# A software pipeline of 16 items, with its loop and both of its ends in other orders

**Profile.** How to read it: one execution, slowest core, us unless ns; L and a number is a source line. 1 busy time by engine, 2 the same in 40 slices (tenths; PEclk the granted TensorE clock), 3 DMA queues, 4 the chain that set the end, 5 groups by cost and what they waited for, 6 DMA issues and landing times. The chain is left out here.

```text
span 1290.1 us, 28149 instructions
## 1 busy us (share of the span) xinstructions
PE 1226.8 (95%) x9740; PEld 992.3 (77%) x9740; DVE 870.9 (68%) x3382; ACT 775.1 (60%) x2658; POOL 329.7 (26%) x750
## 2 busy tenths in 40 slices
PE   5899899999999999999999999999999999999877
PEld 3567778877887888788788788878878887788755
DVE  4674658676786767677676767767676776746464
ACT  2456477565666757566675756567575656655523
POOL 2111431412223141222314131231413115121150
PEclk9999999999999999999999999999999999999999
DMA  7541001010010101001010100001010100000000
GB/s 243 206 178 42 5 2 50 6 42 13 8 45 0 49 4 42 11 8 45 0 49 4 49 4 25 28 0 49 4 49 4 41 13 34 5 6 1 10 1 13
DMA packets 28620, 44.67 MB, mean 35 GB/s; under 512 B 4716, under 2 KB 20620, under 8 KB 28056
## 3 DMA queue, kind: packets, MB, share of 16 engines
q1 hardware_dynamic: 26264, 31.42, 7.2%
q0 software_dynamic: 2304, 12.58, 2.7%
HBM read 37.64 MB, written 6.35 MB: 34 GB/s over the span
## 5 line engine op out<-in xcount | busy, mean ns | idle before, releaser
L938 ACT ACTIVATE A<-A,small_ 128x128 f32<-128x128 f32 x640 | 247.3, 393 | 40.9 <-DVE small_ L1175 40.9
L930 ACT ACTIVATE A<-psum 128x512 f32<-128x512 f32 (+2 forms) x231 | 157.1, 695 | 152.2 <-PE psum L568 79.4
L568 PE MATMUL psum<-cst,A 128*128 128x128 f32 x888 | 131.7, 280 | 23.2 <-DVE A L1185 9.3
L568 PEld LDWEIGHTS psum<-cst,A 128*128 128x128 f32 x888 | 100.3, 142 | 51.9 <-issue 21.6
L938 ACT ACTIVATION_READ_ACCUMULATOR A<-A,small_ 128x1 f32 x640 | 123.4, 193 | 0.0
L1494 POOL TENSOR_SCALAR small_<-small_ 128x1 f32<-128x1 f32 x96 | 19.5, 203 | 383.5 <-DVE small_ L1189 227.1
L1185 DVE TENSOR_TENSOR A<-A,small_ 128x1024 f32<-128x1024 f32 x80 | 98.2, 1227 | 2.7
L938 ACT ACTIVATE sa_p<-sa_p,small_ 128x128 f32<-128x128 f32 x248 | 95.7, 392 | 3.2 <-DVE small_ L1175 3.2
L1175 DVE CUSTOM_DVE_ANT_0 A<-psum,bias 128x128 f32<-128x128 f32 x264 | 58.3, 286 | 52.4 <-PE psum L759 52.4
L1521 POOL DMA_INDIRECT A<-kv_rows,near_at x15 | 17.4, 1160 | 290.3 <-DMA kv_rows<-A 240.8
L1366 DVE SCALAR_TENSOR_TENSOR A<-psum,half_cw,A 128x127 f32<-128x127 f32 (+2 forms) x270 | 70.7, 340 | 28.1 <-ACT A L1062 28.1
(11 more groups left out here) (310 smaller groups left out, 2900.1 us busy)
## 6 DMA issues: line engine op xcount, KB each, us to landing
kv_rows<-A SPq DMA_DIRECT2D x16, 256.0 KB
IN<-in_tokT SPq DMA_DIRECT2D x15, 256.0 KB, 2.7
A<-bias_rows SPq DMA_DIRECT2D x1, 2048.0 KB, 9.4
Wsakv<-in_wsa_kv SPq DMA_DIRECT2D x1, 2048.0 KB, 11.7
Wcakv<-in_wca_kv SPq DMA_DIRECT2D x1, 2048.0 KB, 12.1
ctx_end<-in_tokT SPq DMA_DIRECT2D x16, 128.0 KB, 2.2
out<-x_out SPq DMA_DIRECT2D x16, 128.0 KB, 1.7
IN<-in_ctx SPq DMA_DIRECT2D x15, 128.0 KB, 2.0
```

The source lines that it names most:

```text
L568: mm = pe.transpose(out[:, c * P:(c + 1) * P], src[:, c * P:(c + 1) * P], ident)
L930: return act.activation(out, in_, ACT.Copy)
L938: ins = act.activation(p[:, h * T:(h + 1) * T], p[:, h * T:(h + 1) * T], ACT.Exp, scale=-1.0, bias=sm(part, "nm", w * HU + h, w * HU + h + 1),
```

**Old kernel.**

| | before |
|---|---|
| time, median of 3 runs | 1293.77 us (1291.35 to 1294.54) |
| the profiled execution's own time | 1291.94 us |
| its span | 1290.1 us |
| TensorE (PE) busy | 1226.8 us, 95% of the span |
| VectorE (DVE) busy | 870.9 us, 68% |
| ScalarE (ACT) busy | 775.1 us, 60% |
| GpSimd (POOL) busy | 329.7 us, 26% |
| mean granted TensorE clock | 0.99 |

**Computes.**

```python
def reference(x, ctx_1024, itok, mask, ...):      # x, ctx: (16, 128, 256)
    # L0: windowed attention, 16 heads of 16, one key/value head; gate, RMS norm, centring
    x = _L0_xattn_ref(x, ctx, ctx, Wq, bq, ...)
    # L1: each token attends to the context rows within 1 of its index (gather of 3 rows)
    x = _L1_xattn_ref(x, ctx, itok, gamma_q, gamma_kv, Wq, Wk, Wv, Wo)
    # L2: attention with a relative bias, 16 heads of 64, twice:
    x = attention(x, x, ...) + x          # "sa"
    x = attention(x, context, ...) + x    # "ca"
    # L3: a Mamba-2 block ("m"), then cross attention with 8 heads of 32 ("c3")
    x = _L3_xattn_ref(x, ctx, mask, ...)
    return x
```

**Patch.** The order of the stages in the loop is changed on all four engines, and so are the written-out orders of both ends. No stage, no semaphore wait, no buffer and no instruction within a stage is changed, and `SPARE` stays as it was.

```diff
@@ -117,25 +117,25 @@
 
 
 ORDER = {
-    "PE": "3134143124321343213142413112414432143421413212421414",
-    "Activation": "343414324314142131213413123142321422414",
-    "DVE": "1241231411444324133434134214442214142141113214",
-    "Pool": "4124112443112",
+    "PE": "3143124314323143241312413114214432143421421312421414",
+    "Activation": "434324314314412131312413123142231422414",
+    "DVE": "4123121411444342314334314214442241214141112314",
+    "Pool": "4242113441112",
 }
 
 
 HEAD = {
-    "PE": "ooboobooobooboobobobobooobooooobooobebbebaeaaaebaebecaededdadadaedeacceccdcdecedeccdcecegigfhifgifghgihfgifihghfiigifffigfhfigfigihihfhfhifi",
-    "Activation": "oooobobobobobobobbobabeeaaebeedaaedaecdaaddeccceddccecdccefgfgifghgfifihfigihgiifghifgighfhihfhfi",
-    "DVE": "ooobbooobobbboooooooooobooooobooaebebabebeabebeabddadaadedaedcdceceeccceeecedihifhigfiiffhfgfigfggfgfhifffihfihfiihfiiifgih",
-    "Pool": "oooooobbbbaaebedaecedxedfhfiffhgiiiih",
+    "PE": "obooobooobooooboboboobboooboooboooobebebabeaaaebaebeaceedcddadadeadacecdcecdecedeccdcecegigfhifgifhighgfigifhgfihigifffigfhfigfihgihfihfhifi",
+    "Activation": "oooooboobbobbobbobobaebeaaebeecadcaedeadaaddcceeddccecdccefggfifghifghiffigihigfighifgihgfhihfhfi",
+    "DVE": "ooboboooobbbooboooooooooboooobooeabebabeeabebbeabddaadaddaecddececececceeedceihhififiighffffgigfggfhfigfffihfhifihfiiigihfi",
+    "Pool": "oobobooobbaabedaeecedxedhfiffifigihih",
 }
 
 TAIL = {
-    "PE": "bdbadadbdadbddddcbdabcdabcdacdabdcbaabcdbadafcgagggcagcagacffiegfefgefigfgefieifiefieeeieeeiifeieeihhjjhjhhjhjhjhhjjjhhjhjjhjhjhj",
-    "Activation": "baabadddbddadbdadcabdcbacdbbbcdacgacggcacafgegffefgeigefgefiefiifefieiieieiehhjjhjhjhhjjhjhjhjhjhj",
-    "DVE": "dbaddadcddcadaabadbcadbdabdabddcdaacacdgbagagcagggcfgaeeffeeeffefgieieeieeeieiieefehijhjhhhjhjjhjhjhjhhjhjjjhhjjhjhj",
-    "Pool": "aadcdcdbdadagfgceegeehijhjhhjj",
+    "PE": "bdbadadbdabdcdbdddbadcbadcdacbdcadbaabcdbdacafgaggcgcagcagafifegefgfefigfgifefieiefieeeieeeifieieeihhjjhjhhjhjhjhhjjjhhjhjjhjhjhj",
+    "Activation": "ababaddbdbdaddcaddabdcbcabdbcbdcacgagcgcaafegfgefgfegiefgiefifeifeiefiieieiehhjjhjhjhhjjhjhjhjhjhj",
+    "DVE": "ddaccdadbddaabadabdcadbbadbdcdaddaaccadgbgacagagcaegggfeffeeeffgefieieieeeeieieiefehijhjhhhjhjjhjhjhjhhjhjjjhhjjhjhj",
+    "Pool": "dacdbaddcdaagecgefgeeihjhjhhjj",
 }
```

**After the run.** About level: a run takes 0.47% less time than it did.

| | before | after |
|---|---|---|
| time, median | 1293.86 us (4 runs, 1291.35 to 1294.54) | 1286.07 us (4 runs, 1284.53 to 1287.15) |
| span of the profiled execution | 1290.1 us | 1284.0 us |
| opening: to the loop's first kv0 | 230.38 us | 236.04 us |
| the loop's 11 passes | 823.37 us | 814.63 us |
| its first pass | 77.66 us | 74.29 us |

The ratio of the times is 0.9953, with a 95% interval of 0.9935 to 0.9970: faster by 0.3 to 0.65%. (The quotient of the two medians, 0.9940, lies inside the interval.) The rows from opening to closing are cut at the first matmul of kv0, once in each pass, in the two profiled executions. The loop gives 8.7 us, the closing 3.1 us, and the opening takes 5.7 us back.

What follows compares the result with a forecast made beforehand. The prediction took TensorE to bound the kernel in the loop. From 1293.8 us it took off 2.8 us for the wait ahead of sa_m and 1 us for both ends, giving 1290.2 us, range 1284 to 1297.5.

Steps and rivals of the forecast that it cites:

- TensorE bounds the loop, so only its idle time can come back: Loop, 700 to 800 us: TensorE busy 99.44 of 100 us, same matmuls remain, so only idle time can be given back.
- The idle time is 0.56 us in a pass, 6.2 us in 11: TensorE in one loop pass: two waits, 0.31 us ahead of back0 and 0.25 us ahead of sa_m.
- The wait of 0.25 us ahead of sa_m: Loop: TensorE's wait for ScalarE's move of sa_p1's result from PSUM should go, saving 2.8 us in 11 passes.
- just fits into the 1.7 us behind sa_p0: Loop: the move of a half should just fit while center0 and c3_s run between sa_p0 and sa_p1, 1.7 us.
- The 0.31 us ahead of back0 stay: Loop: TensorE's wait for VectorE ahead of back0's transposes, 0.31 us in a pass, was expected to stay with the order there.
- Both ends together give 1 us, within 4 us: Opening and closing: mostly latencies of the last item or loads, so 1 us saved, uncertain by 4 us either way.

**Why the time fell, and where the prediction was right and wrong.**

**The main cause.** The time fell from 1293.86 to 1286.07 us (ratio 0.9953, 0.9935 to 0.9970) mainly because GpSimd's order in the loop changed. With that one line changed alone, the loop fell from 823.4 to 815.9 us in the profile, against 814.6 us in the full change, and the kernel took 1288.9 us, 3.6 us less than the kernel before in the same session (1292.5 us). With the new order on the other three engines and GpSimd's as before, it took 1291.5 us, the same as before within the interval. With the new order on all four engines and both ends as before it took 1286.2 us. GpSimd's line thus gives 3.6 of 6.3 us by these medians, and nearly all of the loop's gain by the profiles; its eight runs spread from 1284.5 to 1294.0 us, and the profiled one was among the shorter (1285.6 us), so the share is known only roughly.

**How GpSimd's order came to matter.** GpSimd is busy only 26% of the time, but two things in its order held up hat3, TensorE's stage that transposes the normalised input of the last cross attention.
- In every pass: the stage base_ca, an addition over a whole tile (L1574), ran just when VectorE normalised the input of hat3 (L1193). The normalisation took 0.81 us, and 0.41 us with the addition moved ahead of the gather; by that move alone a steady pass fell from 74.52 to 74.11 us, and the kernel took 1289.1 us (ratio to before 0.9970, 0.9954 to 0.9986). With the addition put back into the kernel after, it took 0.81 us again, a pass rose from 74.03 to 74.39 us, and the kernel took 1290.7 us, against 1286.1. The Trainium skill, in "SBUF — State Buffer", section "SBUF: two separate sides", says that of a GpSimd instruction and a VectorE one in a mode that uses both of its ports, the one that starts first holds a shared pair of ports for its whole length, and the other blocks. The trace agrees in the direction, though the normalisation ended only 0.16 us after the addition's record and needs 0.41 us itself, so it did not wait for the end of that record; which mode the normalisation runs in, no run shows.
- In the first pass: the reciprocal root for the Mamba block's norm (L1608) stood behind the gather of context rows, which waited for its rows, and VectorE waited 1.18 us for it. Together with the addition this left TensorE idle for 1.73 us; then the granted clock was at 0.50, the lower of its two levels, from 286 to 288 us, and 32 matmuls (L782) took 3.42 us where the kernel with the addition moved took 1.97. That kernel kept a wait of 1.58 us at the same place, and its clock stayed at 1.00; so the clock's fall followed the longer wait here, but that the wait caused it is not shown. In the new order the gather stands behind this root and behind hat3's (L1495).

GpSimd before, in the first pass; VectorE's result of the Mamba block, waiting; then TensorE behind its idle time, and that stretch (engines PE, PEld, DVE, ACT, POOL, then the clock):

```profile
279.88 1.12 POOL L1521 DMA_INDIRECT A<-kv_rows,near_at  x1 [26.01 <-DMA kv_rows<-A]
281.01 0.41 POOL L1540 COPY cn<-cn 128x256 f32<-128x256 f32 x1
281.39 0.58 POOL L1608 TENSOR_TENSOR small_<-small_,neg_half 128x1 f32<-128x1 f32 x1
```

```profile
282.09 0.49 DVE L1408 SCALAR_TENSOR_TENSOR x<-psum,small_,x 128x256 f32<-128x256 f32 x1 [1.18 <-POOL small_ L1608]
```

```profile
285.60 0.60 PE L568 MATMUL psum<-cst,A 128*128 128x128 f32 x2 [1.73 <-DVE A L1193]
286.13 3.42 PE L782 MATMUL psum<-A 128*64 128x128 f32 x32
```

```profile
286.00:288.00 2.00, 2.00 (x19) 1.87 (x20) 1.97 (x14) 1.76 (x8) 0.30 (x1) 0.50 0.00 0
```

The same with the addition moved ahead of the gather:

```profile
284.92 0.44 PE L568 MATMUL psum<-cst,A 128*128 128x128 f32 x2 [1.58 <-DVE A L1193]
285.29 1.97 PE L782 MATMUL psum<-A 128*64 128x128 f32 x32
```

```profile
286.00:288.00 2.00, 2.00 (x31) 1.83 (x28) 1.97 (x9) 2.00 (x11) 0.00 (x0) 1.00 0.00 0
```

**The sum, as the runs divide it.** Of the loop's 8.74 us, 4.08 us are ten steady passes without the collision (74.57 to 74.16 us on average, by the addition alone), 1.29 us are what the rest of the order adds to these passes, and 3.37 us lie in the first pass (77.66 to 74.29 us): 1.76 us by the addition's move, with the clock staying up, and 1.61 us by the rest, which GpSimd's order alone also brings (first pass 74.27 us). Each of these is the difference of one profiled execution of each kernel.

**The prediction, step by step.**
- *TensorE bounds the loop, so only its idle time can come back.* Right in the main: 7.9 us of waits went. But the loop gave 8.7 us, more than its idle time: in the first pass, matmuls had also run at the lower clock behind the long wait.
- *The idle time is 0.56 us in a pass, 6.2 us in 11.* The size was off: the waits came to 7.9 us, mainly since one pass, read from 700 to 785 us, stood for all eleven and the first has 1.73 us instead of 0.31.
- *The wait of 0.25 us ahead of sa_m (the "sa" probabilities times the values) goes, worth 2.8 us.* The wait went, but its price was mis-sized: with the three engines changed alone, and the wait gone, a steady pass fell by 0.14 us (74.52 to 74.38), 1.5 us in 11.
- *sa_p1 (the transposes of the second half of these probabilities) just fits into the 1.7 us behind sa_p0, those of the first.* No wait appeared. But the reason given was half of it: in the kernel before, VectorE divided the second half's probabilities only at 742.54 us, after sa_p1's new place, and in the new order it fits together with VectorE's, which divides them at 738.48 us. No run moves TensorE's stage alone.
- *The 0.31 us ahead of back0 stay, because the order ahead of it stays.* This is the step that failed. The wait was ahead of hat3, not back0; it was read by its line, which all transposes share. And the order that set it was GpSimd's, which the prediction left unread. It went, and was the larger part of the gain: with the addition moved alone, ten steady passes took 4.08 us less, of the 8.74 us that the whole change takes off the loop.
- *Both ends together give 1 us, within 4 us.* They gave nothing that the runs resolve: with the loop's order alone the kernel took 1286.22 us, with both ends as well 1286.07 us. In the profiles the two ends worked against each other. The new closing was shorter (233.33 to 235.62 us in three kernels, the old one 236.39 to 238.95 us in five), by 3.0 us on average. The new opening was longer (235.12 and 236.04 us, the old one 229.44 to 232.76 us in six), by 4.7 us on average, of which the first pass of the loop gives 1.4 us back (74.29 against 75.74 us with the same loop order behind the old opening).

So the direction and the range held (1290.2 us, 1284 to 1297.5, against 1286.07 us), but in good part by luck: the wait that the prediction meant to remove gave about 1.5 of the 2.8 us forecast, and most of the gain came from a wait that it took to be fixed.

**What stays open.** No run shows why the wait of 0.25 us ahead of sa_m is worth only 0.14 us in a pass, why the clock fell behind a wait of 1.73 us and not behind one of 1.58 us, or what parts the times of the kernel with GpSimd's line changed alone into two groups. It also stays open whether the new opening is worth keeping: with the old one put back into the kernel after it took 1285.18 us, and the runs of the two overlap.

**What to carry to other kernels.**

When an operation is late, look at its own duration before its place in the order: the same instruction at 0.41 us in one place and 0.81 us in another points to a collision, which moving one stage away and back can prove, and the engine to move may be the idlest one. Where a pipeline changes its stages' order, read the first pass of the loop and one steady pass apart, and the orders of all engines that touch the late tile. A line that belongs to a helper does not say which stage it is; count the stages in the order before naming the one that waits.

**What the runs showed of the hardware.**

The collision can cost far more than 0.4 us. In the opening after, VectorE's normalisation of the context met GpSimd's folding of a weight, whose two parts took 7.09 us; it took 3.62 us, where in the opening before it met only the end of the first part and took 0.55. VectorE and GpSimd after, then before:

```profile
134.41 3.62 DVE L1193 TENSOR_SCALAR cn<-IN,small_ 128x256 f32<-128x256 f32 x1
```

```profile
134.34 7.09 POOL L1545 TENSOR_SCALAR Wmi<-Wmi,col 128x1288 f32<-128x1288 f32 x2
```

```profile
132.28 0.55 DVE L1193 TENSOR_SCALAR cn<-IN,small_ 128x256 f32<-128x256 f32 x1
```

```profile
129.13 7.10 POOL L1545 TENSOR_SCALAR Wmi<-Wmi,col 128x1288 f32<-128x1288 f32 x2
```

Each of the two parts is recorded as 3.55 us. So in all three collisions (0.81, 3.62 and 0.55 us) the normalisation ended some 0.15 us after the recorded end of the GpSimd instruction that ran when it began, whether it had begun 0.07 or 3.15 us behind that instruction's start. In these cases VectorE was held until near the end of GpSimd's instruction; it was not slowed in proportion.

After, TensorE then waited 4.16 us, and the stretch behind that wait ran at the lower of the clock's two levels:

```profile
139.77 2.08 PE L759 MATMUL psum<-A 64*128 64x128 f32 x16 [4.16 <-DVE small_ L1175]
```

```profile
140.00:142.00 2.00, 2.00 (x17) 1.78 (x18) 0.05 (x1) 2.00 (x12) 2.00 (x2) 0.50 0.00 0
```

This lies between the third kv0 and the fourth, which took 92.23 us, before 89.23: 3.0 of the 5.7 us by which the loop started later in that execution. The rest lies ahead of the third kv0, which started at 69.22 us, before at 66.26. There TensorE waited 7.2 us for tokens being loaded, before 2.7 us; what that made of the delay, no run separates.

Not every collision costs time. In the loop before, VectorE's normalisation of the "sa" input ran into another addition of GpSimd's (L1569) and took 0.80 us in each pass. With base_ca alone moved it still took 0.80 us, with GpSimd's whole order changed 0.41 us, and a steady pass took 74.16 and 74.17 us on average: TensorE did not wait for it.
